# A state-space layer with an FP4 feed-forward: batch halves in turn, first tiles quantised in a bank, y parts added on GpSimd

**Trace summary.** The page is one execution under the profiler, slowest core; times in us unless marked ns, Lnnn a source line. Parts: engine busy times, 40 slices in busy tenths (PEclk is TensorE's granted clock), DMA queues, the critical chain, the costliest instruction groups (busy, mean ns, idle before and its releaser), DMA issues. The chain is left out here.

```text
span 131.0 us, 2333 instructions
## 1 busy us (share of the span) xinstructions
PE 114.4 (87%) x657; PEld 86.2 (66%) x657; DVE 106.0 (81%) x217; ACT 100.8 (77%) x198; POOL 102.4 (78%) x145
## 2 busy tenths in 40 slices
PE   3800799999949999999999999999799999999992
PEld 3700355446528777757777887777586888788792
DVE  0867949898699879999879998987699899998610
ACT  4287563998858699997799979876959797939840
POOL 4698998699999989999999998994978499630000
PEclk9985555999995999999999999999999999999999
DMA  3990000000000000002001100200020020020202
GB/s 120 323 343 31 3 0 3 0 3 0 0 0 5 0 0 0 0 9 76 0 0 43 39 5 3 80 0 0 0 80 5 0 80 0 0 85 0 83 0 80
DMA packets 3323, 4.90 MB, mean 37 GB/s; under 512 B 496, under 2 KB 1392, under 8 KB 3312
## 3 DMA queue, kind: packets, MB, share of 16 engines
q1 hardware_dynamic: 3168, 4.77, 10.6%
q10 hardware_dynamic: 144, 0.00, 0.1%
HBM read 2.67 MB, written 2.10 MB: 36 GB/s over the span
## 5 line engine op out<-in xcount | busy, mean ns | idle before, releaser
L1140 PE MATMUL ps_u<-wu_T,xq_T 128*128 128x352 f32 x64 | 24.5, 492 | 2.6 <-DVE hq L1590 2.6
L1125 PE MATMUL ps_g<-wg_T,xq_T 128*128 128x352 f32 x64 | 26.0, 489 | 0.1
L1191 PEld LDWEIGHTS ps_o<-wd_T,hq_T 128*128 128x128 f32 x174 | 23.1, 200 | 2.5 <-issue 0.7
L1191 PE MATMUL ps_o<-wd_T,hq_T 128*128 128x128 f32 x174 | 24.4, 285 | 0.0
L807 ACT COPY hq_T<-ps_h 128x384 f32<-128x384 f32 x32 | 15.2, 474 | 6.9 <-PE ps_h L1159 6.8
L801 ACT ACTIVATE silu<-ps_g 128x352 f32<-128x352 f32 x32 | 14.8, 463 | 3.3 <-PE ps_g L1125 2.9
L1590 DVE TENSOR_TENSOR hq<-ps_u,den 128x704 f32<-128x704 f32 (+1 forms) x17 | 14.2, 833 | 2.7 <-PE ps_u L1147 2.7
L1159 PE MATMUL ps_h<-ident,hq 128*128 128x128 f32 x96 | 16.2, 279 | 0.1
L1140 PEld LDWEIGHTS ps_u<-wu_T,xq_T 128*128 128x128 f32 x64 | 11.4, 200 | 7.1 <-DVE hq L1590 3.1
L1159 PEld LDWEIGHTS ps_h<-ident,hq 128*128 128x128 f32 x96 | 12.1, 145 | 5.1 <-issue 3.4
L1545 DVE TENSOR_TENSOR ps_u<-silu,ps_u 128x704 f32<-128x704 f32 (+1 forms) x17 | 14.3, 841 | 1.4 <-PE ps_u L1140 0.8
(11 more groups left out here) (166 smaller groups left out, 248.8 us busy)
## 6 DMA issues: line engine op xcount, KB each, us to landing
x_all<-x_in SPq DMA_DIRECT2D x8, 256.0 KB, 5.1
out<-x_all SPq DMA_DIRECT2D x7, 256.0 KB, 2.0
w_raw<-w_in SPq DMA_DIRECT2D x2, 192.0 KB, 3.9
out<-x_all SPq DMA_DIRECT2D x4, 64.0 KB, 1.6
w_raw<-w_in SPq DMA_DIRECT2D x1, 176.0 KB, 3.9
par<-params_in ACTq DMA_DIRECT2D x1, 3.5 KB, 3.0
```

Source lines behind the costliest of these rows:

```text
L1125: pe.matmul(ps_g[:, 0:I], x_cols(t), wg_T[:, :], start=True, stop=True).then_inc(s_gate, 1)
L1140: pe.matmul(slot(q)[:, j, 0:I], x_cols(t), wu_T[:, :], start=True, stop=True).then_inc(s_up, 1)
L1191: m = pe.matmul(out_cols(t), hq_T[t % NHT][:, c * P:(c + 1) * P], wd_T[:, c, :], start=False, stop=(c == NCH - 1), skip_group_check=True)
```

**Timings so far.**

- time, median of 3 runs: 132.12 us (132.09 to 132.13)
- span of the profiled execution: 131.0 us
- busy: TensorE matmul, VectorE, ScalarE, GpSimd: 114.4, 106.0, 100.8, 102.4 us
- normalising on GpSimd (L434): 28 of 447 ns
- table products on GpSimd (L495, L503, L511, L519): 32 of 1271 to 1275 ns
- copy of transposed xn on ScalarE (L787): 8 of 1110 ns
- second transposes of y (L1181) in the output bank: 29 of 283 ns

**Reference program.**

```python
# x is (4, 1024, 128), I = 352, BLOCK = 16
xn = layernorm(x)
decay = exp(ln_minus_ln_phazor_abs)
phazor = exp((phazor_angle * 1j - decay) * ln_phazor_scale)        # per channel
# filter phazor_init * phazor**t, convolved causally along t (by FFT)
conv = causal_conv(xn, phazor_init * phazor ** t)
y = (conv + last_conv * phazor ** t * phazor) * (1 - exp(-decay * ln_phazor_scale))
# every 16 neighbours: s = max|v| / 6, v / s to the nearest of
# 0, .5, 1, 1.5, 2, 3, 4, 6 (with sign), times s
q = fp4_quant_dequant
h = silu(q(xn) @ q(w_gate).T) * (q(xn) @ q(w_up).T)
out = x + y.real + q(h) @ q(w_down).T
```

**Modification.**

- Groups go through the first halves of all four batches, then the second halves. Scan results are kept in one tile per batch, and the states of all batches are turned in one go (two operations on ScalarE, two on VectorE) in place of sixteen small ones.
- The real and imaginary products with a table become one GpSimd operation of twice the width. For groups 1 to 6 GpSimd also adds both parts of y, and TensorE then transposes one part in place of two.
- For pairs 11 and 13 ScalarE copies the rounded codes out of PSUM and GpSimd multiplies them by the scales, which VectorE did.
- Of every group from 2 on, GpSimd normalises two tiles and ScalarE two; group 1 is all ScalarE's. The statistics come in three sets (groups 0 and 1, 2 and 3, 4 to 7).
- The first group is centred on VectorE, and its first two tiles are quantised in the output bank like the weights (VectorE, ScalarE, TensorE). Its scales are left without the factor of the normalisation, which is put into SiLU and the product of the first four tiles.
- xn is transposed into PSUM in time order, so that the copy out reads and writes without a stride. The first weights are loaded ahead of the second x group. There are 24 dummy transposes in place of 16, and twelve more behind them.
- Biases are constants of the instruction instead of columns, and the written order of each engine is new.

```diff
+    XN_POOL = {(g, j) for g in range(2, NG) for j in range(2)}
+    Y_POOL = list(range(1, NG - 1))
+    H_POOL = [11, 13]
+
+    STAT = ((0, 2), (2, 4), (4, 8))
+    STAT_SLOT = (0, 1, 2)
+    NXV, NXB, NXQ, NU, NY, NC = 4, 3, 4, 3, 4, 2
...
-    x_tiles = x_in.rearrange("b (h p j) d -> (b h) p j d", j=TG, p=P)
-    out_tiles = out.rearrange("b (h p j) d -> (b h) p j d", j=TG, p=P)
+    WARM = 24
+
+    x_tiles = x_in.rearrange("b (h p j) d -> h b p j d", j=TG, p=P)
+    out_tiles = out.rearrange("b (h p j) d -> h b p j d", j=TG, p=P)
...
+        w_amax = slot(0)[:, 0, 0:WB]
+        w_inv_up = slot(0)[:, 0, 128:128 + GU // BLK]
+        total = slot(0)[:, 1, 0:TG]
+        first_amax = slot(0)[:, 1, 32:32 + XBG]
+        first_inv = slot(0)[:, 1, 64:64 + XBG // 2]
...
+            load_x(0)
+            load_w(0)
+            load_x(1)
+            load_w(1)
+            load_w(2)
...
-            def centre(j):
-                pool.wait_ge(s_tot, 1)
-                pool.tensor_scalar(xc[:, j * D:(j + 1) * D], x_all[:, j, :], 2.0, total[:, j:j + 1],
-                                   ALU.mult, ALU.subtract).then_inc(s_xc, 1)
...
-            def demodulate_re(g):
-                pool.wait_ge(s_xnTc, g + 1)
-                if g == 0:
-                    pool.wait_ge(s_intab, 1)
-                if g >= NU:
-                    pool.wait_ge(s_gre, g - NU + 1)
-                pool.tensor_tensor(u_re[g % NU][:, :], xn_T[g % NU][:, :], in_re[:, :], ALU.mult).then_inc(s_ure, 1)
-
-            def demodulate_im(g):
+            def demodulate(g):
                 pool.wait_ge(s_xnTc, g + 1)
                 if g == 0:
                     pool.wait_ge(s_intab, 2)
                 if g >= NU:
+                    pool.wait_ge(s_gre, g - NU + 1)
                     pool.wait_ge(s_gim, g - NU + 1)
-                pool.tensor_tensor(u_im[g % NU][:, :], xn_T[g % NU][:, :], in_im[:, :], ALU.mult).then_inc(s_uim, 1)
-
-            def modulate_re(g):
+                pool.tensor_tensor(u[g % NU][:, :, :], in_tab[:, :, :],
+                                   xn_T[g % NU][:, :].unsqueeze(1).to_broadcast([P, 2, GT]), ALU.mult).then_inc(s_u, 1)
+
+            def modulate(g):
                 pool.wait_ge(s_gre, g + 1)
-                if g == 0:
-                    pool.wait_ge(s_outtab, 1)
-                if g >= NY:
-                    pool.wait_ge(s_sum, TG * (g - NY + 1))
-                pool.tensor_tensor(y_re[g % NY][:, :], g_re[g % NST][:, :], out_re[:, :], ALU.mult).then_inc(s_yre, 1)
-
-            def modulate_im(g):
                 pool.wait_ge(s_gim, g + 1)
                 if g == 0:
                     pool.wait_ge(s_outtab, 2)
                 if g >= NY:
                     pool.wait_ge(s_sum, TG * (g - NY + 1))
-                pool.tensor_tensor(y_im[g % NY][:, :], g_im[g % NST][:, :], out_im[:, :], ALU.mult).then_inc(s_yim, 1)
+                pool.tensor_tensor(y[g % NY][:, :, :], state[:, g % B, :, :], out_tab[:, :, :],
+                                   ALU.mult).then_inc(s_y, 1)
+
+            def add_y_parts(g):
+                pool.wait_ge(s_y, g + 1)
+                pool.tensor_tensor(y[g % NY][:, 0, :], y[g % NY][:, 0, :], y[g % NY][:, 1, :],
+                                   ALU.add).then_inc(s_ysum, 1)
+
+            def scale_codes(q):
+                pool.wait_ge(s_code, H_POOL.index(q) + 1)
+                if q >= NH:
+                    pool.wait_ge(s_hT, PAIR * (q - NH + 1))
+                pool.tensor_tensor(hq_blocks(q), code_blocks(q), pair_scales(den[q % ND], 0, PAIR),
+                                   ALU.mult).then_inc(s_hqp, 1)
...
+            def turn_part(k):
+                act.wait_ge(s_gim, B)
+                act.wait_ge(s_init, 7)
+                act.mul(turn_parts[:, k, :], last_state(1),
                         (neg_turn, cos_t[:, GT:GT + 1])[k]).then_inc(s_part, 1)
...
             def copy_xnT(g):
                 act.wait_ge(s_xnT, g + 1)
                 if g >= NU:
-                    act.wait_ge(s_ure, g - NU + 1)
-                    act.wait_ge(s_uim, g - NU + 1)
-                act.copy(in_tiles(xn_T[g % NU]), ps_x[:, :].rearrange("d (j p) -> d j p", j=TG)).then_inc(s_xnTc, 1)
+                    act.wait_ge(s_u, g - NU + 1)
+                act.copy(xn_T[g % NU][:, :], ps_x[:, :]).then_inc(s_xnTc, 1)
...
+                if t < TG:
+                    act.wait_ge(s_half, 1)
+                    act.activation(silu[q % NS][:, j, :], ps_g[:, 0:I], ACT.Silu,
+                                   scale=half_rs[:, t:t + 1]).then_inc(s_silu, 1)
+                else:
+                    act.activation(silu[q % NS][:, j, :], ps_g[:, 0:I], ACT.Silu).then_inc(s_silu, 1)
...
+            def copy_codes(q):
+                k = H_POOL.index(q)
+                act.wait_ge(s_hr, q + 1)
+                if k >= NC:
+                    act.wait_ge(s_hqp, k - NC + 1)
+                act.copy(code_of(q)[:, :, :], in_slot(q)).then_inc(s_code, 1)
...
-                for _n in range(16):
-                    pe.transpose(ps_o[:, 0:P], ident[:, :], ident[:, :])
+                for _n in range(WARM):
+                    pe.transpose(ps_g[:, 0:P], ident[:, :], ident[:, :])
+
+            def open_banks():
...
+            def open_first():
+                pe.wait_ge(s_unit, 1)
+                for c in range(2):
+                    m = pe.matmul(ps_o[:, c * P:(c + 1) * P], unit[0][:, :], unit[0][:, :],
+                                  start=(c == 0), stop=(c == 1))
+                m.then_inc(s_fopen, 1)
+
+            def keep_warm(_n):
+                for _k in range(4):
+                    pe.transpose(ps_g[:, 0:P], ident[:, :], ident[:, :])
+
+            def round_first():
+                pe.wait_ge(s_fbig, 1)
+                pe.wait_ge(s_unit, 2)
+                pe.matmul(first_half(ps_o), unit[0][:, :], first_half(xbig[0]), start=False, stop=False,
+                          skip_group_check=True)
+                pe.matmul(first_half(ps_o), unit[1][:, :], first_half(xbig[0]), start=False, stop=True,
+                          skip_group_check=True).then_inc(s_fr, 1)
...
-                pe.matmul(out_cols(t), in_tiles(y_re[g % NY])[:, j, :], ident[:, :], start=False, stop=False,
-                          is_transpose=True, skip_group_check=True)
-                pe.matmul(out_cols(t), in_tiles(y_im[g % NY])[:, j, :], ident[:, :], start=False, stop=True,
-                          is_transpose=True, skip_group_check=True).then_inc(s_sum, 1)
+                parts = 1 if g in Y_POOL else 2
+                for k in range(parts):
+                    m = pe.matmul(out_cols(t), in_tiles(y[g % NY][:, k, :])[:, j, :], ident[:, :], start=False,
+                                  stop=(k == parts - 1), is_transpose=True, skip_group_check=True)
+                m.then_inc(s_sum, 1)
...
+            def centre(n):
+                ts = slice(2 * n, 2 * n + 2)
+                dve.wait_ge(s_tot, n + 1)
+                dve.scalar_tensor_tensor(xc[:, xcols(0, n)].rearrange("p (j d) -> p j d", d=D), x_all[:, ts, :], 2.0,
+                                         total[:, ts].unsqueeze(2).to_broadcast([P, 2, D]), ALU.mult,
+                                         ALU.subtract).then_inc(s_xc, 1)
...
+            def divide_first():
+                dve.wait_ge(s_xrec, 1)
+                dve.wait_ge(s_fopen, 1)
+                dve.tensor_tensor(blocks(first_half(ps_o)), blocks(first_half(xc)),
+                                  spread(first_inv), ALU.mult).then_inc(s_fv, 1)
+
+            def scale_first():
+                dve.wait_ge(s_fr, 1)
+                dve.tensor_tensor(blocks(first_half(xv[0])), blocks(first_half(ps_o)),
+                                  spread(den_x[0][:, xblks(0, 0)]), ALU.mult).then_inc(s_fq, 1)
...
+                if PAIR * q < TG:
+                    dve.wait_ge(s_half, 1)
+                    for j in range(j0, j1):
+                        t = PAIR * q + j
+                        dve.wait_ge(s_silu, t + 1)
+                        dve.wait_ge(s_up, t + 1)
+                        dve.scalar_tensor_tensor(in_slot(q, j, j + 1), in_slot(q, j, j + 1), half_rs[:, t:t + 1],
+                                                 silu[q % NS][:, j:j + 1, :], ALU.mult, ALU.mult).then_inc(s_h, 1)
+                    return
...
+            def turn_state(k):
+                dve.wait_ge(s_part, k + 1)
+                dve.wait_ge(s_gre, B)
+                dve.scalar_tensor_tensor(turned[:, k, :], last_state(0), (cos_t, sin_t)[k][:, GT:GT + 1],
+                                         turn_parts[:, k, :], ALU.mult, ALU.add).then_inc(s_turned, 1)
```

More of the change, by code:

```diff
@@ L112, in build @@
         xq_T = [sb(f"xq_T{k}", [P, GT]) for k in range(NXQ)]
[L113 to L118, removed]
+        u = [sb(f"u{k}", [P, 2, GT]) for k in range(NU)]
+        state = sb("state", [P, B, 2, GT])
+        y = [sb(f"y{k}", [P, 2, GT]) for k in range(NY)]
```

(178 more changed lines are left out.)

853 lines of the change are left out of this document (395 added, 458 removed).

**Predicted.** The prediction took TensorE to bound the kernel from about 40 us on. Its sum was 132.1 - 2.9 (transposes) - 2.0 (head) - 1.0 (30 to 40 us) + 0.6 (waits) = 126.8 us, range 124.0 to 130.3.

**Outcome.** Faster: a run takes 1.1% less time than it did.

The changed kernel is faster than the kernel before by 1.1%: the ratio is 0.989 (95% interval 0.985 to 0.993), which is about 130.8 us against 132.2 us. The medians of all 14 runs are 131.95 and 132.18 us, and include disturbed runs that the ratio leaves out. The profiled execution took 130.81 us, of which 129.0 us lie in the span; the span before was 131.0 us. The forecast was 126.8 us with 124.0 to 130.3 us.

What follows compares the result with a forecast made beforehand.

Steps and rivals of the forecast that it cites:

- new orders: Whole kernel: the engines' new written orders leave about 0.6 us of waits, added to the sum.
- I expect the first projections about 2 us sooner: Head: centring and half the first group off GpSimd, earlier weights and more dummy transposes bring projections about 2 us sooner.
- The 1 us between 30 and 40 us: Between 30 and 40 us TensorE idles 2.2 us; three statistics sets and half of xn on ScalarE recover about 1 us.
- The transposes: Stretch that TensorE bounds: GpSimd adds y parts for six middle groups, 24 transposes go at 0.12 us each, 2.9 us.
- from about 40 us on, TensorE sets the time: From about 40 us on: TensorE, busy 19.79, 19.52 and 20.00 us in stretches of 20 us, bounds the kernel.
- at or near full clock: From about 40 us on: TensorE's granted clock was taken as full or nearly so, with no term in the sum.
- the strongest way to the other side: From 60 us on: GpSimd's 7.6 us of additions delay x and y parts, TensorE waits, about 134 us; chance of slower 0.09.

**Why the prediction was wrong.**

The direction was right, the size was not: 126.8 us was forecast, about 130.8 us came, above the top of the range (130.3 us).

**The main cause: three more loads of ScalarE's function tables, about 4.4 us of time.** Both kernels call SiLU once on one column of 128 values, a dummy that only loads its table early. The change writes this dummy ahead of the small exponential of the decay rate. The kernel before had two table loads; the changed one has five, of 1.28 us each, and the three new ones stand ahead of the exponential (5.08 us), of the sine (11.40 us) and of the first real SiLU (22.22 us), on the way to the first tiles. With only the exponential moved back ahead of the dummy SiLU, the kernel took 0.956 of the time before, about 126.4 us, where the changed kernel took 0.989, about 130.8 us. The same late exponential put into the kernel before made that one 1.8% slower, about 134.6 us. With a second dummy SiLU right behind the late exponential, which put one load into a wait and took away the two later ones, the changed kernel took about 128.7 us. The prediction read the diff of ScalarE's order as "new orders" with 0.6 us of waits, and did not ask which function each instruction of the order needs.

**The step that failed: "I expect the first projections about 2 us sooner".** They came 1.5 us later (19.26 against 17.76 us). The up projections of the fourth pair of tiles, ahead of which TensorE has nearly the same work in both kernels, came 2.0 us later (40.59 against 38.56 us). With the exponential first, the first projection starts at 14.37 us, 3.4 us sooner than before, and the fourth pair's at 35.47 us, 3.1 us sooner; so the loads cost 5.1 us there, in which a slower clock of the head is contained. The gain of 3.1 us is not what the prediction put first, though. With the exponential first and no more dummy transposes than before, the fourth pair's up projections start at 37.82 us, 0.7 us sooner than before: that is what centring on VectorE, half of the first group quantised in the bank and weights loaded early are worth there. The other 2.35 us are the work of the dummy transposes, which kept the granted clock at 1.00 between 10 and 20 us, where it is 0.50 without them.

**The 1 us between 30 and 40 us** did not come. From the first projection to the up projections of the fourth pair it is 20.8 us before, 21.3 us after, and 21.1 us with the exponential first. TensorE's longest wait there, for VectorE's quantised h, is 1.95 us after and was 1.89 us before, and VectorE was busy for 10.00 of 10 us. What the three sets of statistics or the shared normalising bring by themselves was not tried.

**The transposes: 2.9 us forecast, 2.4 us measured.** With both parts of y transposed by TensorE again the changed kernel took about 133.2 us instead of 130.8 us. The price of 0.12 us each was right only where TensorE bounds the kernel. That is behind 84 us, where 16 of the 24 transposes brought 2.0 us. The 8 ahead of it brought 0.4 us: between 63.83 and 84.67 us the chain that ended last is VectorE's and holds nothing of TensorE's. So "from about 40 us on, TensorE sets the time" did not hold in the changed kernel, and a little of the term was lost by it.

**The clock: not in the sum, and worth about 1.7 us between the two profiled executions.** From the up projections of the fourth pair to the end of the span the changed kernel takes 88.4 us and the kernel before 92.4 us, 4.0 us more, and the transposes are 2.4 us of that. Before, the granted clock was 0.50 between 40 and 42 us and 0.77 between 42 and 44 us (1.2 GHz in part), with TensorE busy throughout. After, half clock lies between 10 and 20 us (0.66), where TensorE is busy for 5.41 us. Two kernels that do the same work from the fourth pair on show the price: with the exponential first the clock stands at 0.83 between 30 and 40 us and the stretch to the end takes 90.1 us, with the second dummy SiLU it is 1.00 and takes 88.4 us, and 1.45 us of the difference lie between VectorE's second and third writing of the quantised h. The shortfall from full clock in that place is 1.7 us with the exponential first (0.54 and 0.60 in the stretches of 2 us at 36 and 38 us) and 1.7 us before (0.88, 0.50 and 0.77 at 38, 40 and 42 us). So about 1.7 us of the 4.0 us is a matter of where half clock falls, estimated from those traces and not tried by itself; the prediction passed over it when it wrote "at or near full clock".

**GpSimd as a new bound (the strongest way to the other side)** did not come: with its six additions gone the kernel was slower, not faster, and nothing of GpSimd's stands in the chain that ended last behind 10 us.

In the two profiled spans, 131.0 and 129.0 us, the account is -2.4 us (transposes), about -1.7 us (clock), +2.0 us (up to the fourth pair: -3.1 us by design and dummies, +5.1 us by the loads and the head's clock) and 0.1 us of small things not taken apart, -2.0 us in all. The times differ by less, about 1.4 us, since the profiled execution of the kernel before had more half clock than most. Its mean granted clock was 0.935; of twenty further executions of that kernel, five had 0.935, with spans of 130.8 to 131.3 us, and fifteen had 0.961 or 1.00, with 129.8 to 130.2 us. Against those the changed kernel's 129.0 us is only 0.8 to 1.2 us shorter. At clock 1.00 the kernel before was no quicker than at 0.961 (130.1 to 130.2 against 129.8 to 130.2 us), so that the clock gave the changed kernel anything against a usual execution is not shown.

The kernel with the exponential first took about 126.4 us, close to the 126.8 us that was forecast for the changed one. That is luck in part: its 1 us between 30 and 40 us did not come, the transposes brought 0.5 us less than the sum has, the head 1.1 us more at the fourth pair, and the clock was not in the sum.

**What to carry to other kernels.**

Before a new order of ScalarE is priced, write the function beside each instruction and count the table loads, those for one-element helpers too; a dummy call that is to load a table early has to stand behind the last use of any other table. The rule of the Trainium skill in "ScalarE: Activation LUTs", section "Table sets: the hidden batching unit", fits: batch calls by set, not by function; here it was worth about 4.4 us (0.956 of the time of the kernel before with the exponential ahead of the dummy SiLU, 0.989 behind it). The load at 6.59 us that fell into a wait cost nothing (the next work started at 8.47 instead of 8.49 us), and the two that it replaced, 2.57 us of loading ahead of the first tiles, had cost 2.3 us. Look also which stretch half clock falls in, since a quicker head can move it into a dearer one: with the exponential first, more dummy transposes brought 2.35 us ahead of the fourth pair, and 1.4 us of that was lost again behind it. A transpose that leaves TensorE brings its full time only where TensorE stands in the chain.

**What the runs showed of the hardware that was not expected.**

**One load serves SiLU and sine.** In the kernel before, the sine at 10.03 us and the real SiLU at 19.31 us run behind the load for the dummy SiLU (7.27 us), with none between; in the changed kernel, where the exponential's table was loaded last, the sine's own load (11.40 us) did not serve SiLU, which got one more (22.22 us).

**Small VectorE operations wait for a wide one of GpSimd.** Timelines of VectorE and of GpSimd after, where the states of all batches are turned, 128 x 4 elements each:

```profile
...
79.85 0.88 DVE L1687 SCALAR_TENSOR_TENSOR turned<-state,cos_t,turn_parts 128x4 f32<-128x4 f32 x1
80.64 1.20 DVE L1687 SCALAR_TENSOR_TENSOR turned<-state,sin_t,turn_parts 128x4 f32<-128x4 f32 x1
...
```

```profile
...
78.34 2.35 POOL L543 TENSOR_TENSOR u<-in_tab,xn_T 128x1024 f32<-128x1024 f32 x1
80.67 1.16 POOL L500 TENSOR_TENSOR xt<-xbig,xv 128x512 f32<-128x512 bf16 x1
...
```

They take 0.88 and 1.20 us and end within 0.05 us of GpSimd's 128 x 1024 product (80.69 us) and the subtraction behind it (81.83 us). The statistics' first addition at 36.43 us, 128 x 16 elements, took 1.46 us in the same way until GpSimd's product of 35.50 to 37.84 us ended; the like operation right behind it, at 37.81 us, took 0.18 us. All three read both inputs from SBUF. The Trainium skill, "SBUF — State Buffer", section "Who interferes with whom", has it that a VectorE instruction with two SBUF inputs contends with a GpSimd instruction that reads SBUF, and the traces agree. The two turns stand in the chain that ended last with 1.91 us, and wider products can make such stalls longer; what they cost in the end was not tried.
